# Two graph attention blocks on one core: elus, weight splits and attention rows moved between and beside the passes

## The chip, the cores and the metric

The kernel runs on one core of a Trainium2 chip. The metric is the device time of one execution in microseconds (us). Engines are named as the profile names them: PE is TensorE's matmul, PEld its weight load, DVE is VectorE, ACT is ScalarE, POOL is GpSimd and SP is SyncE, whose queue here only issues DMAs.

## The reference

Two blocks of graph attention (GAT) follow each other over the same 1250 nodes and 20000 edges plus one loop for each node. Each block adds its result to its input and normalizes. Cut to what matters:

```python
def gat_layer(x, W, a_src, a_dst, bias, src, dst, heads, out_c, concat):
    h = (x @ W).reshape(n, heads, out_c)
    al_s = einsum('nhc,hc->nh', h, a_src);  al_d = einsum('nhc,hc->nh', h, a_dst)
    e = leaky_relu(al_s[src] + al_d[dst], 0.2)
    m = segment_max(e, dst)
    ex = exp(e - m[dst])
    z = segment_sum(ex, dst)
    alpha = ex / (z[dst] + 1e-16)
    out = segment_sum(h[src] * alpha[:, :, None], dst)
    out = out.reshape(n, heads * out_c) if concat else out.mean(axis=1)
    return out + bias
# block 0: 768 -> 8 heads x 96,  elu, -> 1 head x 768
# block 1: 768 -> 4 heads x 512, elu, -> 1 head x 768
x = layernorm(x + block0(x));  x = layernorm(x + block1(x))
```

## The kernel before

**Layers and tiles.** The nodes are cut into T = 10 tiles of P = 125. The edges are turned once into a dense matrix `counts` (source tile by all 1250 destinations), so that a head is dense work. There are 14 attention passes, numbered g: 0 to 7 are the heads of block 0's first layer, 8 (`G0`) is block 0's second layer, 9 to 12 (`G1` and on) are the heads of block 1's first layer, 13 (`G2`) its second layer. A head of block 1 is 512 wide and is taken in CC = 4 chunks of 128. A finished piece of h (a head of block 0, or a chunk of block 1) is numbered n: 0 to 7, then 8 to 23.

**One pass.** `maxima(g)` finds the greatest attention score of each node on DVE (L1391, ten times 1.4 us). From it comes `p_b`, a row of 1250 numbers that every partition must hold. In heads that row goes through DRAM: PE turns it (L774), ACT copies it, SP stores it (L518) and loads it back in all partitions (L525, `p_rows` to `p_b`). In second layers PE writes it into all partitions itself (`spread_row`, L765), and ACT and DVE copy it from PSUM. The same holds for the row of source scores (`as_rows`), which the maxima read. Then `weights_of(g)` makes the attention weights, a source tile t at a time: DVE `sub(t)` (L1439), ACT exp (L1093), DVE `mul(t-1)` by the counts (L1454), and, where the weights go to PE as two fp16 halves, ACT `high(t-1)` (L1101) and DVE `low(t-2)` (L1461). PE multiplies the weights with the features (`chunk`, L949 in block 1, with chunk number -1 for the sums z; L877 in second layers). z is inverted and spread over the partitions by `turn_z` (L804), `invert_z`, `spread_z` (L816) and ACT's `z_out` (L1121, tile `zb`).

**The elu of a piece n** is a chain between two engines: DVE `elu_scale` (L1482, from PSUM by `zb`), ACT `elu_exp` (exp L1126, relu L1129), DVE `elu_sum` (L1489), ACT `elu_high` (L1135), DVE `elu_low` (L1496). The two halves stand in `hl_out`, which SP stores to the DRAM scratch `h1s` (L532, L535). `out_free` lets the next piece's `elu_high` write `hl_out` only when the store before has landed (`h1_in_dram`). A few pieces (`h_out`) stay in SBUF.

**Splits.** Block 1's second weight matrix is cast to fp16 halves while block 1's first layer runs: SP loads a piece to `stage` (`late_io`, L568, L561), ACT (L1051) and DVE (L1351) split it (`split_jobs`), and it is stored to `w2b_s`. `LATE_AT` says with which chunk's elu a pair of pieces goes. ACT and DVE both run `split_jobs` in program order with the elus.

**Order.** There is no scheduler: each engine's program is written by hand and semaphores tie them together. In `weights_of(g, beside)`, `beside(t)` is work put between the tiles. In a head of block 0 that is the elu of the head before. In the heads of block 1 it is the features of the head after the next (`head_features` on PE, L693 and L696; `head_high` on ACT, L1221; `head_low` on DVE, L1613), LAG = 3 tiles late. POOL's queue loads what second layers need: h1s back in its turned layout (`load_h1t`, L410, L415) and the weights (`w2b_early`, L478).

## Time and profile before

| | |
|---|---|
| time, median of 3 runs | 1833.71 us (1833.21 to 1836.44) |
| the profiled execution | 1829.33 us, its span 1827.4 us |
| PE | 1437.8 us busy (79%) |
| PEld | 983.3 us (54%) |
| DVE | 1232.0 us (67%) |
| ACT | 566.7 us (31%) |
| POOL | 86.1 us (5%) |
| chain that ended last | PE 54%, DVE 25%, DMA 7%, issue 6%, ACT 5% |
| mean granted TensorE clock | 0.883 of full speed |

Times in the trace count from the span's start. The chain is followed back from the last instruction: at each step to what released it. No engine bounds the whole: PE and DVE take turns, and the shares of DMA and "issue" in the chain are time in which neither worked for it.

### The profile page before, as it was taken

Reading aid. Unit: us, or ns where it says so; the run is one execution under the profiler, and the core shown is the slowest. Engines: PE = TensorE matmul, PEld = TensorE weight load, DVE = VectorE, ACT = ScalarE, POOL = GpSimd, SP = SyncE. Lnnn points to the kernel's source line nnn. Section 1 sums busy time; section 2 is a strip of 40 time slices with the busy share of each in tenths; the row PEclk is TensorE's granted clock in tenths of the full one; section 3 lists DMA queues with packets and bytes.
Section 4 is the critical chain, followed back from the end, with each engine's and each line's share of the span. In section 5 each row is a group of like instructions: output and inputs, shape, how many; then the busy total and the mean of one; then the engine's idle time right before and its main releaser. Section 6 shows DMA issues by size and latency. Waiting matters only on the chain.

```text
span 1827.4 us, 20793 instructions
## 1 busy us (share of the span) xinstructions
PE 1437.8 (79%) x7551; PEld 983.3 (54%) x7551; DVE 1232.0 (67%) x1803; ACT 566.7 (31%) x721; POOL 86.1 (5%) x156
## 2 busy tenths in 40 slices
PE   6898924555555789868989699699897797999697
PEld 3666712332222347756866355355453355888586
DVE  7789849999999766887435573964965731113874
ACT  3244412433343531142012333533534531000420
POOL 6000000000000000000001000000000001000000
PEclk9999967787777779978989899799898698999799
DMA  3245211111111144303334224346336255110032
GB/s 109 57 127 168 77 45 47 38 51 52 52 52 38 38 98 125 107 35 98 108 125 119 85 74 99 75 113 104 86 59 125 24 62 197 60 57 23 0 99 79
DMA packets 98903, 145.78 MB, mean 80 GB/s; under 512 B 55822, under 2 KB 73030, under 8 KB 96104
## 3 DMA queue, kind: packets, MB, share of 16 engines
q1 hardware_dynamic: 87956, 84.97, 19.3%
q0 software_dynamic: 10864, 59.67, 10.6%
q8 instruction: 57, 0.93, 0.2%
q14 instruction: 26, 0.21, 0.0%
HBM read 105.65 MB, written 38.96 MB: 79 GB/s over the span
## 4 chain that ended last, share of the span: by engine, by line
PE 54%; DVE 25%; DMA 7%; issue 6%; ACT 5%; SPq 1%; DVEq 1%; POOL 0%; ACTq 0%; POOLq 0%
PE PS L693 15%; PE PS L877 11%; PE PS L696 7%; DVE ring L1391 7%; PE PS L792 6%; PE PS L949 5%; PE PS L734 4%; DVE ring L1439 3%; DVE areg L1454 3%; DMA stage<-in_L_gnn_W 2%; DVE ring L1454 2%; DMA p_b<-p_rows 1%; DVE hl_out L1496 1%; PE PS L816 1%; DVE ring L1489 1%
## 5 line engine op out<-in xcount | busy, mean ns | idle before, releaser
L949 PE MATMUL PS<-areg,hreg 125*128 125x375 f16 (+1 forms) x1440 | 262.0, 340 | 1.6 <-DVE ring L1482 1.5
L792 PE MATMUL PS<-areg,hreg 125*128 125x375 f32 (+1 forms) x480 | 211.3, 593 | 64.5 <-DVE areg L1454 64.5
L1093 ACT ACTIVATE ring<-ring,al_low 125x1250 f32<-125x1250 f32 x140 | 187.1, 1336 | 178.5 <-DVE ring L1439 177.2
L1439 DVE SCALAR_TENSOR_TENSOR ring<-p_b,al_rest 125x1250 f32<-125x1250 f32 x140 | 211.2, 1517 | 26.8 <-DMA p_b<-p_rows 24.7
L877 PE MATMUL PS<-hreg,areg 125*125 125x385 f16 (+1 forms) x1200 | 207.1, 335 | 19.0 <-DVE areg L1461 19.0
L949 PEld LDWEIGHTS PS<-areg,hreg 125*128 125x128 f16 x1440 | 140.5, 98 | 116.4 <-DVE ring L1482 2.3
L877 PEld LDWEIGHTS PS<-hreg,areg 125*125 125x125 f16 x1200 | 167.2, 140 | 57.0 <-issue 19.4
L792 PEld LDWEIGHTS PS<-areg,hreg 125*128 125x128 f32 x480 | 99.6, 217 | 157.3 <-issue 88.7
L1528 DVE CUSTOM_DVE_ANT_0 wbuf<-PS,wbuf 125x768 bf16<-125x768 f32 x40 | 36.7, 955 | 143.9 <-ACT hreg L1198 117.4
L1454 DVE SCALAR_TENSOR_TENSOR areg<-ring,counts 125x1250 f32<-125x1250 f32 x80 | 116.5, 1456 | 14.6 <-ACT ring L1093 14.6
L1391 DVE CUSTOM_DVE_ANT_0 ring<-wbuf,nomask 125x1250 bf16<-125x1250 f32 x80 | 111.1, 1457 | 18.4 <-DMA wbuf<-as_rows 18.2
L693 PE MATMUL PS<-areg,ring 96*125 96x384 f16 (+1 forms) x560 | 118.9, 330 | 5.6 <-issue 5.4
L734 PE MATMUL PS<-areg 128*125 x528 | 109.6, 351 | 17.0 <-issue 10.0
L693 PE MATMUL PS<-wbuf,xt 128*125 128x512 f16 x360 | 117.2, 396 | 6.8 <-DVE hreg L1613 6.7
L1315 DVE TENSOR_SCALAR areg<-areg,p_b 128x1250 f16 x176 | 95.3, 585 | 25.6 <-PE PS L734 16.4
L774 PE MATMUL PS<-ident,pcol 125*20 125x125 f32 x12 | 4.1, 342 | 129.9 <-DVE pcol L1420 129.9
L693 PE MATMUL PS<-areg,xt 128*125 128x384 f16 (+1 forms) x360 | 88.9, 347 | 16.6 <-DVE hreg L1613 15.8
L1489 DVE SCALAR_TENSOR_TENSOR ring<-ring 128x1250 f32<-128x1250 f32 (+1 forms) x24 | 35.0, 1458 | 98.9 <-ACT ring L1129 98.9
L734 PEld LDWEIGHTS PS<-areg 128*125 x528 | 71.5, 137 | 53.9 <-issue 37.9
L949 PE MATMUL PS<-areg,ones 125*128 125x375 f16 (+1 forms) x240 | 60.8, 401 | 40.3 <-DVE areg L1461 40.3
L693 PEld LDWEIGHTS PS<-areg,ring 96*125 96x125 f16 (+1 forms) x560 | 77.2, 138 | 21.2 <-issue 5.7
L1454 DVE SCALAR_TENSOR_TENSOR ring<-ring,counts 125x1250 f32<-125x1250 f32 x60 | 87.4, 1457 | 0.5
(195 smaller groups left out, 2016.1 us busy)
## 6 DMA issues: line engine op xcount, KB each, us to landing
xt<-x1t POOLq DMA_DIRECT2D x40, 375.0 KB, 3.4
p_b<-p_rows SPq DMA_DIRECT2D x12, 1220.7 KB
hreg<-in_L_gnn_W SPq DMA_DIRECT2D x48, 256.0 KB, 4.8
h1s<-hl_out SPq DMA_DIRECT2D x28, 312.5 KB, 7.2
ring<-h1s POOLq DMA_DIRECT2D x10, 875.0 KB, 4.9
stage<-in_L_gnn_W SPq DMA_DIRECT2D x32, 192.0 KB, 6.7
w2b_s<-arow SPq DMA_DIRECT2D x32, 192.0 KB, 7.5
wbuf<-as_rows SPq DMA_DIRECT2D x8, 610.4 KB
```

What stands on the lines that cost most here:

```text
L693: last = nc.tensor.matmul(o, lhs(k, l), rhs(k, 0, c, w), start=k == 0 and l == 0, stop=k == chunks - 1 and l == 1)
L696: last = nc.tensor.matmul(o, lhs(k, 0), rhs(k, 1, c, w), start=False, stop=False)
L734: last = nc.tensor.matmul(PS[0:P, q, 0:w], oh_dst[:, slot * GRP + k, :], oh_src[:, slot * GRP + k, c:c + w], start=False, stop=False)
L792: last = nc.tensor.matmul(PS[:, bank + q, 0:w], h0[0:P, t, g, :], a32[0:P, t, c:c + w], start=t == 0, stop=t == T - 1)
L877: last = nc.tensor.matmul(PS[0:P, b + i, 0:w], ahl[0:P, la, t, d * P:(d + 1) * P], hl2[0:P, lh, t, c:c + w], start=begin and la + lh == 0, ...
L949: last = nc.tensor.matmul(PS[:, bank + q, 0:w], lhs, ahl[0:P, l, t, c:c + w], start=t == 0 and i == 0, stop=t == T - 1 and i == len(terms) ...
L1093: nc.scalar.activation(ring[0:P, j % 2, :], ring[0:P, j % 2, :], ACT.Exp, bias=al_low[0:P, g % 2, t:t + 1]).then_inc(exp_done, 1)
L1315: nc.vector.tensor_scalar(oh_src[:, slot * GRP + k, :], node_iota, edge_cols[:, bass.ds(g * GRP + k, 1)], None, ALU.is_equal)
L1391: nc.vector.tensor_tensor_reduce(out=junk_[0:P, junk_free(), 0:end - c], in0=row[0:P, c:end], in1=nomask[0:P, t, c:end], scale=1.0, scalar ...
L1439: nc.vector.scalar_tensor_tensor(out=ring[0:P, j % 2, :], in0=p_b[0:P, 0, :], scalar=al_rest[0:P, g % 2, t:t + 1], in1=p_b[0:P, 1, :], op0 ...
L1454: nc.vector.scalar_tensor_tensor(out=to, in0=ring[0:P, j % 2, :], scalar=1.0, in1=counts[0:P, t, :], op0=ALU.min, op1=ALU.mult).then_inc(m ...
L1489: nc.vector.scalar_tensor_tensor(out=ring[0:width, at, :], in0=ring[0:width, at + 1, :], scalar=1.0, in1=ring[0:width, at, :], op0=ALU.min ...
```

## The change

**A, heads of block 0.** The copies of 1/z (`z_out`), the elu's scale, exp, relu, sum and high half come one weights tile later, and its low half moves into the row maxima of the head after, behind the first one (`low_of_head`). **B.** The halves of head 6 stay in `hl_out`, and block 0's second layer reads them there; the load of the first features tile (`load_first`) is issued at the end of the last head's weights and waits no longer for the last heads. **C.** In both second layers PE multiplies tile 0's high half of the weights first and its low half when that is there. **D, first head of block 1.** Both rows are spread by PE as in second layers, in place of their trips through DRAM, and most features of heads 0 and 1 are placed beside the weights (`BESIDE_FIRST`). **E.** Splits stand behind an elu and no more ahead of it, and those of each third chunk stand at tile 5 of the next head's weights. **F, last head of block 1.** The sums' pass (chunk -1) and chunk 0 run together, tile by tile, beside its weights; for that the elu of head 2's last chunk (`ELU_W`) is done inside those weights, in other memory. **G.** POOL issues the loads for block 1's second layer as soon as its weights are stored and the last head's weights are done.

```diff
+        BESIDE_W = 5
+        ELU_W = HA + KB - CC - 1
+        BESIDE_FIRST = [range(5 + t, 6 + t) for t in range(7)] + [range(12, 18), range(18, 20)]
...
+        def late_of(n):
+            return LATE_AT[n - HA] if (n - HA) % CC != CC - 2 else range(0)
...
-        h_out = {HA - 1: h_last[0], HA + KB - 2: h_last[1], HA + KB - 1: h_last[0]}
+        h_out = {HA - 2: hl_out[:, :, :], HA - 1: h_last[0], HA + KB - 2: h_last[1], HA + KB - 1: h_last[0]}
...
@@ POOL @@
             pool.wait_ge(mul_done, T * HA)
-            load_h1t(h1t_a, h1s_0, HA - 1, HA, D1)
+            load_first(h1t_a, h1s_0, HA - 2, HA)
+            load_rest(h1t_a, h1s_0, HA - 2, HA, D1)
...
+            pool.wait_ge(ul_done, ELU_W + 1)
...
+            pool.wait_ge(lo_done, T * HL[G2])
             for k, n, view in w2b_early:
                 pool.dma_start(view, w2b_s[:, k:k + n]).then_inc(w2b_in[0], 16)
+            load_first(h1t_b, h1s_1, KB - 2, HA + KB)
             for k, n, view, tiles in W2B_LATE:
...
@@ SP @@
             store_rows(G1, 2, 1)
-            load_as(G1)
             late_io(LATE[0])
             late_io(LATE[1])
-            row_of_m(G1, lambda: store_rows(G1 + 2, 2, 2))
+            store_rows(G1 + 2, 2, 2)
...
@@ PE, second layers @@
                 for t in range(T):
+                    if t == 0:
+                        pe.wait_ge(hi_done, q0 + 1)
+                        for d in range(4):
+                            tile(0, d, out_of(g, d), True, False, ((0, 0), (0, 1)))
                     pe.wait_ge(lo_done, q0 + t + 1)
...
@@ PE, first head of block 1 (beside the features of head 1) @@
+                    spread_row(al_src[0:P, G1, :], (3, 4, 5), PIECES)
...
+                if t == 4:
+                    pe.wait_ge(m_done, G1 + 1)
+                    spread_row(pcol[0:P, 0, :], (3, 4, 5), PIECES)
+                    spread_row(pcol[0:P, 1, :], (0, 1, 2), PIECES)
...
+                joint = k in (0, HB - 1)
+                for c1 in range(1 if joint else 0, CC):
...
                             chunk(k + 1, -1, t - 1)
+                            if k + 2 == HB:
+                                chunk(k + 1, 0, t - 1)
...
@@ ACT, heads of block 0 @@
-                    if 4 <= t < 7:
-                        z_out(g - 1, CA, [t - 4])
-                    if t == 7:
+                    if 5 <= t < 8:
+                        z_out(g - 1, CA, [t - 5])
+                    if t == 8:
                         elu_exp(g - 1, CA, g - 1, 2)
-                    if t == 9:
+                    if t == 10:
                         elu_high(g - 1, CA, 2)
...
@@ ACT (and DVE alike), heads of block 1 @@
             def elu(n):
-                split_jobs(LATE_AT[n - HA])
                 elu_exp(n, 128, n, 0)
                 elu_high(n, 128, 0)
+                split_jobs(late_of(n))
                 act.wait_ge(ul_done, n + 1)
...
@@ DVE, heads of block 0 @@
+                    if g >= 2:
+                        dve.wait_ge(u_done, g - 1)
+                    maxima(g + 1, lambda t: low_of_head(g - 2) if t == 1 and g >= 2 else None)
...
@@ DVE, heads of block 1 @@
+                def beside(t):
+                    if t >= LAG and k + 2 < HB:
                         head_low(k + 2, t - LAG)
+                    if t == BESIDE_W:
+                        split_jobs(LATE_AT[k * CC + CC - 2])
+                    if k + 2 == HB and t == 4:
+                        dve.wait_ge(chunk_done, ELU_W - HA + 1)
+                        elu_scale(ELU_W, 128, 3 * ((5 * (HB - 2) + CC) % 2), 0)
+                    if k + 2 == HB and t == 6:
+                        elu_sum(ELU_W, 128, 0)
+                    if k + 2 == HB and t == 8:
+                        elu_low(ELU_W, 128, 0)
+                        split_jobs(late_of(ELU_W))
```

What stands where, at three places. First, ACT's queue through the weights of one head of block 0 (`ring` is the buffer of the weights and of the elu, `zb` the spread 1/z). Before:

```order
L1113 ACTIVATE zb<-PS,eps_c 1x375 x2
L1093 ACTIVATE ring<-ring,al_low 125x1250 x4
L1121 ACTIVATE zb<-PS 96x500
L1093 ACTIVATE ring<-ring,al_low 125x1250
L1121 ACTIVATE zb<-PS 96x375
L1093 ACTIVATE ring<-ring,al_low 125x1250
L1121 ACTIVATE zb<-PS 96x375
L1093 ACTIVATE ring<-ring,al_low 125x1250
L1126 ACTIVATE ring<-ring,b1 96x1250
L1129 ACTIVATE ring<-ring,b1 96x1250
L1093 ACTIVATE ring<-ring,al_low 125x1250 x2
L1135 ACTIVATE hl_out<-ring,eps_c 96x1250
```

The same place of the changed kernel:

```order
L1147 ACTIVATE zb<-PS,eps_c 1x375 x2
L1127 ACTIVATE ring<-ring,al_low 125x1250 x5
L1155 ACTIVATE zb<-PS 96x500
L1127 ACTIVATE ring<-ring,al_low 125x1250
L1155 ACTIVATE zb<-PS 96x375
L1127 ACTIVATE ring<-ring,al_low 125x1250
L1155 ACTIVATE zb<-PS 96x375
L1127 ACTIVATE ring<-ring,al_low 125x1250
L1161 ACTIVATE ring<-ring,b1 96x1250
L1163 ACTIVATE ring<-ring,b1 96x1250
L1127 ACTIVATE ring<-ring,al_low 125x1250
L1168 ACTIVATE hl_out<-ring,eps_c 96x1250
```

Five exps and no longer four stand ahead of the first copy of 1/z, and one and no longer two stand behind the elu's exp and relu.

Second, ACT's queue through two elus of block 1's first head (chunks 1 and 2; `stage` is a piece of weights that a DMA brings). Before:

```order
L1083 ACTIVATE row_out<-PS 20x125
L1051 ACTIVATE arow1<-stage 128x384 x2
L1126 ACTIVATE ring<-ring,b1 128x1250
L1129 ACTIVATE ring<-ring,b1 128x1250
L1135 ACTIVATE hl_out<-ring,eps_c 128x1250
L1051 ACTIVATE arow1<-stage 128x384 x2
L1126 ACTIVATE ring<-ring,b1 128x1250
L1129 ACTIVATE ring<-ring,b1 128x1250
L1135 ACTIVATE hl_out<-ring,eps_c 128x1250
```

The same place of the changed kernel, up to the next weights:

```order
L1117 ACTIVATE row_out<-PS 20x125
L1161 ACTIVATE ring<-ring,b1 128x1250
L1163 ACTIVATE ring<-ring,b1 128x1250
L1168 ACTIVATE hl_out<-ring,eps_c 128x1250
L1085 ACTIVATE arow1<-stage 128x384 x2
L1161 ACTIVATE ring<-ring,b1 128x1250
L1163 ACTIVATE ring<-ring,b1 128x1250
L1168 ACTIVATE hl_out<-ring,eps_c 128x1250
L1127 ACTIVATE ring<-ring,al_low 125x1250 x2
```

The split that stood ahead of each elu now stands behind it, and that of the later chunk is gone from between the elu and the weights.

Third, PE's queue at the end of the last head's sums (`ones` gives the sums z, `hreg` holds the features; two rows are three products; a tile has four rows of sums and six of a chunk). Before:

```order
L949 MATMUL PS<-areg,ones 128x375 x2
L949 MATMUL PS<-areg,hreg 128x500
L949 MATMUL PS<-areg,hreg 128x375 x2
L949 MATMUL PS<-areg,hreg 128x500
L949 MATMUL PS<-areg,hreg 128x375 x2
L949 MATMUL PS<-areg,hreg 128x500
L949 MATMUL PS<-areg,hreg 128x375 x2
```

In the changed kernel one tile there is:

```order
L969 MATMUL PS<-areg,ones 128x500
L969 MATMUL PS<-areg,ones 128x375 x2
L969 MATMUL PS<-areg,ones 128x500
L969 MATMUL PS<-areg,ones 128x375 x2
L969 MATMUL PS<-areg,hreg 128x500
L969 MATMUL PS<-areg,hreg 128x375 x2
L969 MATMUL PS<-areg,hreg 128x500
L969 MATMUL PS<-areg,hreg 128x375 x2
L969 MATMUL PS<-areg,hreg 128x500
L969 MATMUL PS<-areg,hreg 128x375 x2
```

Before, chunk 0's ten tiles stood behind all ten tiles of the sums; now each tile's six products for the sums are followed by its nine for chunk 0.

## Rows read from the trace of the kernel before

**Rows 1.** Waits over the span: who waited, for what, us, times, longest.

```profile
DVE ring L1489 <- ACT ring L1129: 98.9, 17, 11.9
ACT arow L1051 <- DMA stage<-in_L_gnn_W: 73.0, 14, 12.0
```

**Rows 2.** Timeline, a head of block 0: start, us, operation, [idle before, releaser].

```profile
455.61 1.46 DVE L1454 SCALAR_TENSOR_TENSOR areg<-ring,counts 125x1250 f32<-125x1250 f32 x1 [1.66 <-ACT ring L1093]
460.71 1.58 DVE L1482 TENSOR_TENSOR ring<-PS,zb 96x500 f32<-96x500 f32 x3 [0.71 <-ACT zb L1121]
463.70 1.34 ACT L1129 ACTIVATE ring<-ring,b 96x1250 f32<-96x1250 f32 x1
```

**Rows 3.** Timeline, DVE in the last head of block 0.

```profile
655.86 1.46 DVE L1454 SCALAR_TENSOR_TENSOR areg<-ring,counts 125x1250 f32<-125x1250 f32 x1 [4.88 <-ACT ring L1093]
```

**Rows 4.** Chain that ended last, between block 0's last two heads.

```profile
620.24 11.93 DMA p_b<-p_rows
```

**Rows 5.** Timeline, start of block 0's second layer.

```profile
679.24 0.52 POOL L410 DMA_DIRECT2D ring<-h1s  x1 [22.33 <-DMA h1s<-hl_out]
689.00 0.87 PE L693 MATMUL PS<-areg,ring 96*125 96x384 f16 x2 [5.39 <-issue]
699.32 0.49 PE L693 MATMUL PS<-areg,ring 96*125 96x384 f16 x2
```

**Rows 6.** Timeline, block 0's second layer: weights and aggregation.

```profile
797.38 1.25 ACT L1101 ACTIVATE areg<-ring 125x1250 f16<-125x1250 f32 x1
801.79 51.93 PE L877 MATMUL PS<-hreg,areg 125*125 125x385 f16 x300 [9.52 <-DVE areg L1461]
829.40 1.46 DVE L1461 TENSOR_TENSOR areg<-ring,areg 125x1250 f16<-125x1250 f32 x1
```

**Rows 7.** Timeline, PE's spread in block 0's second layer, then block 1's first head.

```profile
785.65 6.62 PE L765 MATMUL PS<-ident,pcol 125*128 125x125 f32 x40 [5.45 <-DVE pcol L1420]
1021.58 1.52 DVE L1439 SCALAR_TENSOR_TENSOR ring<-p_b,al_rest 125x1250 f32<-125x1250 f32 x1 [18.16 <-DMA p_b<-p_rows]
1025.83 0.66 PE L693 MATMUL PS<-areg,xt 128*125 128x512 f16 x1 [14.53 <-DVE hreg L1613]
```

**Rows 8.** Timeline, elus of block 1's first head, up to the next weights.

```profile
1118.33 0.27 SPq L525 DMA_DIRECT2D p_b<-p_rows  x1
1121.39 1.46 DVE L1489 SCALAR_TENSOR_TENSOR ring<-ring 128x1250 f32<-128x1250 f32 x1 [9.90 <-ACT ring L1129]
1139.99 1.46 DVE L1489 SCALAR_TENSOR_TENSOR ring<-ring 128x1250 f32<-128x1250 f32 x1 [11.71 <-ACT ring L1129]
1145.30 2.94 DVE L1439 SCALAR_TENSOR_TENSOR ring<-p_b,al_rest 125x1250 f32<-125x1250 f32 x2
```

**Rows 9.** Timeline, DVE in block 1's second and third head.

```profile
1239.89 1.59 DVE L1482 TENSOR_TENSOR ring<-PS,zb 128x500 f32<-128x500 f32 x3 [1.05 <-PE PS L949]
1275.21 2.95 DVE L1439 SCALAR_TENSOR_TENSOR ring<-p_b,al_rest 125x1250 f32<-125x1250 f32 x2
1369.70 1.59 DVE L1482 TENSOR_TENSOR ring<-PS,zb 128x500 f32<-128x500 f32 x3 [1.05 <-PE PS L949]
1385.74 1.59 DVE L1482 TENSOR_TENSOR ring<-PS,zb 128x500 f32<-128x500 f32 x3 [1.42 <-PE PS L949]
1403.06 2.95 DVE L1439 SCALAR_TENSOR_TENSOR ring<-p_b,al_rest 125x1250 f32<-125x1250 f32 x2
```

**Rows 10.** Tile h1s: SP's 21 stores, from their issue to their landing.

```profile
DMA to landing us min/median/max: 3.6/7.1/10.2
```

**Rows 11.** Window, last head's weights: PE (instructions), PEld, DVE, ACT, POOL, clock, DMA share, GB/s.

```profile
1403.00:1448.00 45.00, 22.09 (x60) 7.68 (x61) 43.69 (x34) 27.78 (x23) 0.36 (x1) 0.51 0.30 43
```

**Rows 12.** Timeline, start of block 1's second layer.

```profile
1508.81 0.53 POOL L478 DMA_DIRECT2D hreg<-w2b_s  x1 [105.45 <-DMA w2b_s<-arow]
1528.82 0.87 PE L693 MATMUL PS<-hreg,ring 128*125 128x384 f16 x2 [12.71 <-issue]
1547.19 0.49 PE L696 MATMUL PS<-hreg,ring 128*125 128x384 f16 x2
```

More of the change, by code:

```diff
@@ L872, in second_layer, with tile @@
                 n0 = 0 if g == G0 else T
-                def tile(t, d, b, begin, end):
-                    for la, lh in ((0, 0), (0, 1), (1, 0)):
+                def tile(t, d, b, begin, end, terms=((0, 0), (0, 1), (1, 0))):
+                    for la, lh in terms:
                         for i, (c, w) in enumerate(HALVES):
@@ L1184, in _ @@
                 else:
-                    for t in range(T + 1):
+                    for t in range(T + LAG):
                         activate(t)
@@ L1623, in elu, with beside_first @@
                 dve.wait_ge(ul_done, n + 1)
[L1624 to L1639 removed]
+                split_jobs(late_of(n))
+            head_low(0, 0)
+            maxima(G1, lambda t: head_low(0, (t + 2) // 4) if t in (2, 6) else None)
+            head_low(0, 3)
+            head_low(0, 4)
+            split_jobs(LATE[0])
+            second_row(G1)
+            def beside_first(t):
+                for i in BESIDE_FIRST[t] if t < len(BESIDE_FIRST) else ():
+                    head_low(i // T, i % T)
+                if t == 4:
+                    split_jobs(LATE[1])
+            weights_of(G1, beside_first)
             for k in range(HB):
                 n = HA + k * CC
[L1642 removed]
+                if k >= 1 and n - 1 != ELU_W:
                     elu(n - 1)
```

172 lines of the change are left out of this document (93 added, 79 removed).

## The prediction

> **What bounds the kernel now.** I read the page first: no engine is full, and the chain that ended last goes back and forth between PE and DVE. So the change must be costed stage by stage, and I went to the waits, then to the timeline of each stage that the diff touches. The two largest waits that the change aims at are in [rows 1]: DVE waits 98.9 us in 17 places to sum an elu, because ACT's exp and relu are late, and ACT waits 73.0 us in 14 places for the staged weights which it splits ahead of those two operations. Most of block 1's first layer then hangs on elus that hang on a DMA. The window of the last head's weights shows the other weakness: DVE is busy 43.69 of 45 us, PE only 22.09, at a granted clock of 0.51 of full speed, its lower level of 1.2 GHz [rows 11].
>
> **The change part by part.**
>
> *Heads of block 0 (A).* DVE waits 1.66 us for an exp that stands behind a copy of 1/z, and 0.71 us for the last copy [rows 2]. Both go. A new wait comes: the exp of tile 9 now stands behind the elu's exp and relu, 2 x 1.34 us [rows 2]. DVE's one multiplication per tile covers part of it; by the slots I put it at 1.1 us. Five heads gain 1.66 + 0.71 - 1.1, 1.3 each, some 6.4; I book 5.5, since a low half behind the first maximum may wait a little. Between the last two heads the row p_b comes by a DMA of 11.93 us [rows 4] that SP issues after the sub pass of the head before, which now ends 2.4 us sooner. In the last head the 4.88 us wait [rows 3] shrinks to its new form, 1.1 us: 3.7. **Sum 11.6**, bounds 6 (maxima take it back) and 14.
>
> *Features of block 0's second layer (B).* Before, POOL's load waited 22.33 us for a store, and PE began at 689.00 after 5.39 us idle; its second tile began at 699.32 [rows 5]. Now the first tile's load waits for six heads only, the first tile runs under the last elu, and tile 1 can start near 693.0: 6.3 less the 3.7 booked above, less 0.8 for products at the lower clock. **1.8**, bounds 0 and 4.
>
> *High half first (C).* PE started at 801.79, when DVE's low half was there; ACT's high half ended at 797.38 + 1.25 = 798.6 [rows 6]. But the low half of tile 7 ends at 829.40 + 1.46 = 830.86, so the lows came every (830.86 - 801.79) / 7 = 4.15 us, and PE takes 24 products of 51.93 / 300 = 0.173 us, 4.15 too, waits included [rows 6]. Starting 3.2 us sooner makes PE wait for the lows; only PE's small lag at tile 7 is won, some 0.95 in each of two layers. **1.9**, bounds 0 and 6.4.
>
> *First head's rows by PE (D).* Before: DVE waits 18.16 us for p_b and PE sits idle 14.53 us, and its first products then take 0.66 us, twice the usual, which costs some 2.3 until the clock is back [rows 7]. Now PE pays 30 products for the rows; 20 of them took 6.62 us [rows 7] partly at the lower clock, so I take 7.2 for 30. DVE's subs come up to 40 us sooner but it must also do the features' low halves in between, and PE then waits for the last of those and the last weights: by slots about 5.6. 14.53 + 2.3 - 7.2 - 5.6 = **4.0**. Bounds 0 (the head stays bound by features that DVE and ACT must deliver) and 11.
>
> *Elus of the first head (E).* Waits of 9.90 and 11.71 us before the sums of chunks 1 and 2 [rows 8], both ACT behind stage. With the splits behind the elu they go. An elu is then its own chain: scale 1.58, exp and relu 2.7, sum, high, low 1.46, 1.34, 1.46 [rows 2, 8], with handoffs 8.7 us. Two other things now come last: the load of p_b, issued at 1118.33 [rows 8], lands 11.93 later [rows 4], at 1130.3; and chunk 2's high half must wait for the landing of chunk 1's store (median 7.1, at most 10.2 [rows 10]), after which come 2.9 us of halves and a split of 1.0, which gives 1130 to 1133. The scale of chunk 1 was at 1109.9 (1121.39 less the wait and itself), its low half would end at 1118.6, its store land near 1127. I take weights at 1133.0 where they were at 1145.30: **12.3**, bounds 8 and 15.
>
> *Second head.* Here PE becomes the limit: scales wait 1.05 us for PE, and passes of a chunk come 1385.74 - 1369.70 = 16.04 us apart [rows 9]. Chunk 2's scale would be at 1239.89 + 16.04 = 1255.9, its low at 1264.6, against weights at 1275.21: 10.6, of which PE's features give **10.0**. *Third head.* Chunk 2's scale at 1385.74 waited for PE; + 8.7 = 1394.4 against 1403.06 [rows 9]: **8.7**. Bounds for both together 12 and 21.
>
> *Last head (F).* Counted from the weights' start S (before 1403.06), its last chunk ended when PE fell idle, 1528.82 - 12.71 = 1516.1 [rows 12], S + 113.05. Now one pass of 16.04 moves beside the weights. DVE's weights grow by an elu's three operations (4.5) and splits, 6.8 in all; this elu was hidden under PE before. A tile of sums and chunk 0 is 15 products, 1.60 + 1.07 = 2.7 us, so the last one ends 1.1 us later than before; and as all this stands where the clock was 0.51 [rows 11] and starts only after the elu's scale (tile 4, S + 18.6), I charge 3.9 for products at the lower clock. -16.04 + 6.8 + 1.1 + 3.9: gain **4.2**.
>
> *Start of the last layer (G).* Before, POOL's load of weights was issued at 1508.81 after waiting 105.45, PE stood 12.71 idle, and its first tile ended at 1547.7 [rows 12], 31.1 after 1516.1 by my count from its last sum. Both loads are now issued after the last head's weights, 50 us earlier. The tile took 1547.7 - 1528.8 = 18.9 us, part of it at the lower clock, and I leave it so; the last elu (8.7) fits beside its first chunks, and 2.0 is for the last two chunks, which may wait for it. 31.1 - 20.9 = **10.2**, bounds 6 and 14.
>
> Extra DMAs: none; the splits' loads and stores stay as many, SP's queue is passed by no new one, and the row trips of the first head go (four issues). In the sum they are nothing, for SP is idle beside PE's work; without that cover each would be 0.5.
>
> **Sum.** 11.6 + 1.8 + 1.9 + 4.0 + 12.3 + 10.0 + 8.7 + 4.2 + 10.2 = 64.7. The profiled execution was 1829.33, so 1764.6; the median shown lies 4.4 higher, so **1769.0 us**.
>
> **The rivals.**
>
> *The joint pass stays at the lower clock.* The window's 0.51 [rows 11] may hold through all ten tiles of sums and chunk 0: 5.3 us each instead of 2.7. Starting at S + 18.6 they end at S + 72 instead of S + 55.7: 16 more, 1785. For it: DVE feeds PE a tile each 4.2 us, and PE stood idle between tiles before. Against it: PE's work in that window rises by half. Beside this, the Trainium skill (TensorE: Matmul & The Clock Gate, What's actually happening) says that "the default state is throttled, and activity releases the throttle": by that rule alone the busier pass would come back to full clock, and the sum as made stands.
>
> *Elus bound by the landing of stores.* If a store takes 10.2 and not 7.1 us [rows 10], chunks 1 and 2 of each head wait some 3 more, and SP's queue, which also loads the stage, can add as much: 14 in all, 1783. The Trainium skill (DMA: Bandwidth & Descriptors, Specifications) gives 512 B as the least transfer for full line rate; the stores' rows are shorter. For it: stage loads of up to 12.0 us [rows 1]. Against: from the second head on, PE's 16.04 us per chunk hides it.
>
> *More is won:* no loss to the clock in the last head (3.9), tile 0 of the last layer in 96 products of 0.173 [rows 6], 16.6 us and not 20.9 (4.3), the first head's new wait smaller (3): 1758.
>
> *Slower than before.* The same stores, but late by so much that each elu waits past PE's pass: seven places (chunks 1 and 2 of three heads, chunk 1 of the last). All 64.7 are eaten when each costs 64.7 / 7 = 9.2 more than the pass of 16.04 that covers it: landings from 25.3 us on, where the longest seen is 10.2. At 30 us: 7 x 14 = 98, that is 1867.
>
> *The change does nothing:* PE passes, not elus, bound every head, and each wait removed comes back as idle of the other engine. Against: PE itself is idle at the starts of heads, 14.53 us once [rows 7]. 1834.
>
> **How the numbers follow.** Forecast 0.62 (own range 1760 to 1779), lower clock 0.12, landing 0.10, more 0.08, slower 0.05, nothing 0.03. The range 1753 to 1786 holds the first four cases but for their tails. Faster by over 0.2% 0.92, within 0.2% 0.03, slower 0.05; 0.2% is 3.7 us, about what a measurement of this kernel tells from no change.
>
> **What would show it.** A: waits of 1.66 and 4.88 gone, one near 1.1 at the last multiplication, heads 1.1 us shorter. D: PE's gap of 14.53 gone, subs some 40 us earlier. E: DVE's waits for relu fall from 98.9 to some 50 (2.8 in each of 17), ACT's for stage to under 10. Weights of heads 1, 2, 3 start earlier than the end of the head before by 12.3, 10.0, 8.7. F: clock over 0.6 in the last head's weights. G: PE's idle before the last layer under 3 us. The prediction is wrong if gains of one stage vanish in the next, above all if ACT or DVE queues, now holding more work beside the weights, stretch the weights passes.

## The result, and the profile after

The changed kernel takes 1782.16 us (median of 4, 1780.64 to 1784.34) where the kernel before took 1833.46 beside it: ratio 0.9719, interval 0.9703 to 0.9736. It is faster by 51 us. The forecast was 64.7 less and 1769.0 us; the range 1753 to 1786 holds the result, near its upper end, and the likeliest case's own range of 1760 to 1779 does not. The profiled execution took 1780.64 us, with a span of 1778.8 and a mean granted clock of 0.903.

What each stage gave is read by its landmarks, in both traces from the span's start. The column "gained here" counts what was gained since the landmark above. These are two single traces, so what is due to an accident of either stands in the column too.

| landmark | before | after | gained here | forecast |
|---|---|---|---|---|
| end of block 0's last multiplication by counts | 671.0 | 662.1 | 8.9 (A) | 11.6 |
| first weights of block 0's second layer | 792.96 | 785.05 | -1.0 (B) | 1.8 |
| end of its aggregation over the first five destination tiles (300 products) | 853.7 | 844.9 | 0.9 (C) | 0.95 |
| scale of chunk 0, block 1's first head | 1100.23 | 1088.90 | 2.5 (D) | 4.0 |
| weights of head 1 | 1145.30 | 1127.27 | 6.7 (E) | 12.3 |
| weights of head 2 | 1275.21 | 1250.41 | 6.8 (E) | 10.0 |
| weights of head 3 | 1403.06 | 1371.72 | 6.5 (E) | 8.7 |
| TensorE ends the last chunk | 1516.1 | 1476.6 | 8.2 (F) | 4.2 |
| second tile of the last layer | 1546.9 | 1499.7 | 7.6 (G) | 10.2 |
| end of the span | 1827.4 | 1778.8 | 1.5 (C) | 0.95 |

All steps but B have the sign that was forecast. E gave 20.0 of its 31.0.

The waits over the span (who waited, for what, us, times, longest), against [rows 1]:

```profile
DVE ring L1550 <- ACT ring L1163: 44.7, 16, 2.8
ACT hl_out L1168 <- DMA h1s<-hl_out: 27.6, 5, 11.5
POOL hreg L491 <- DMA w2b_s<-arow: 57.1, 1, 57.1
```

DVE's 98.9 us for the relu are 44.7, and ACT's wait for stage is gone from ahead of the elus. A new line stands in its place: ACT waits 27.6 us for stores of h1s to land, once 11.5 us.

That place is chunk 2 of block 1's first head. ACT's timeline there, then SP's (for SP the second number is the time that the issue itself took), against [rows 8]:

```profile
1111.57 1.34 ACT L1163 ACTIVATE ring<-ring,b 128x1250 f32<-128x1250 f32 x1
1124.40 1.34 ACT L1168 ACTIVATE hl_out<-ring,eps_c 128x1250 f16<-128x1250 f32 x1 [11.50 <-DMA h1s<-hl_out]
...
1106.59 0.27 SPq L539 DMA_DIRECT2D p_b<-p_rows  x1
1106.90 0.38 SPq L546 DMA_DIRECT2D h1s<-hl_out  x1
1107.33 8.98 SPq L549 DMA_DIRECT2D h1s<-hl_out  x1
1116.35 3.26 SPq L582 DMA_DIRECT2D w2b_s<-arow  x1
```

The elu of chunk 2 is through with its relu at 1112.9, but its high half may not overwrite `hl_out` before chunk 1's store is in DRAM. That store stands right behind the load of p_b: its issue alone takes 8.98 us, and the chain of waits has it land 16.99 us after 1107.33. Before, the splits had kept the two further apart: p_b's load was issued at 1118.33 [rows 8] and the same store at 1125.74, 7.4 us behind it, and it landed 9.8 us after its issue.

Block 0's heads. The windows are its heads 2 to 5, by the starts of their weights (window, us, then PE, PEld, DVE, ACT, POOL, clock, DMA share, GB/s); in a fence of its own PE's turn of z in heads 2 and 3, each with the 18 products behind it, and DVE's wait in head 3:

```profile
385.03:434.85 49.82, 27.94 (x91) 15.25 (x91) 48.16 (x55) 20.41 (x20) 0.00 (x0) 0.81 0.16 48
434.85:487.52 52.67, 31.84 (x91) 17.56 (x91) 48.31 (x57) 20.33 (x20) 0.00 (x0) 0.73 0.14 45
487.52:537.35 49.83, 27.94 (x91) 15.25 (x91) 48.17 (x57) 20.45 (x20) 0.00 (x0) 0.81 0.16 48
537.35:589.97 52.62, 31.79 (x91) 17.57 (x91) 48.30 (x55) 20.34 (x20) 0.00 (x0) 0.73 0.15 45
```

```profile
393.93 1.25 PE L817 MATMUL PS<-ident,zb 1*125 1x1 f32 x10
395.11 6.58 PE L805 MATMUL PS<-areg,hreg 125*128 125x500 f32 x18
443.81 2.25 PE L817 MATMUL PS<-ident,zb 1*125 1x1 f32 x10
446.00 9.45 PE L805 MATMUL PS<-areg,hreg 125*128 125x500 f32 x18
458.21 1.46 DVE L1514 SCALAR_TENSOR_TENSOR areg<-ring,counts 125x1250 f32<-125x1250 f32 x1 [1.73 <-ACT ring L1127]
```

Heads take 49.8 and 52.6 us in turn, where they took 50.8 to 51.2 before. The same instructions run in both. In a long head TensorE turns z at its lower level of 1.2 GHz (2.25 us, and 1.25 at 2.4 GHz), the products behind it take 9.45 us and not 6.58, the copies of 1/z come late, and an exp stands behind them: the wait of 1.66 us that A was to remove [rows 2] is back, as 1.73.

Start of block 0's second layer, against [rows 5]:

```profile
674.45 0.84 PE L706 MATMUL PS<-areg,ring 96*125 96x384 f16 x2
687.30 0.88 PE L706 MATMUL PS<-areg,ring 96*125 96x384 f16 x2 [2.17 <-DMA ring<-h1s]
698.50 0.49 PE L706 MATMUL PS<-areg,ring 96*125 96x384 f16 x2
```

The second tile begins 12.0 us sooner than before (687.30 for 699.32), but it starts at the lower clock, as the first had before; it takes 11.2 us where the tile then took 7.8, and the third (707.12 before) is 8.6 ahead.

Last head and last layer, against [rows 11, 12]: the window of its weights, then PE around the sums and chunk 0, then PE and POOL at the last layer.

```profile
1371.72:1416.72 45.00, 27.95 (x139) 13.71 (x137) 44.47 (x37) 29.59 (x26) 1.06 (x2) 0.85 0.33 52
```

```profile
1390.37 3.31 PE L969 MATMUL PS<-areg,hreg 125*128 125x500 f16 x9 [7.51 <-DVE wbuf L1542]
1396.37 1.23 PE L969 MATMUL PS<-areg,ones 125*128 125x500 f16 x6
1397.44 1.77 PE L969 MATMUL PS<-areg,hreg 125*128 125x500 f16 x9
1416.29 1.24 PE L969 MATMUL PS<-areg,ones 125*128 125x500 f16 x6 [3.63 <-DVE areg L1521]
...
1481.53 0.87 PE L706 MATMUL PS<-hreg,ring 128*125 128x384 f16 x2 [4.93 <-issue]
```

```profile
1469.95 0.53 POOL L491 DMA_DIRECT2D hreg<-w2b_s  x1 [57.11 <-DMA w2b_s<-arow]
1472.91 0.53 POOL L417 DMA_DIRECT2D ring<-h1s  x1
```

The clock in the weights is 0.85, not 0.51: of the rows shown only the first tile's products are slow (3.31 us for nine, later 1.77). PE still idles 4.93 us at the last layer, since POOL's loads wait until 1469.95 for the last weight pieces to be in DRAM.

### The profile page after: what moved, and what is told of

Same layout as the page of the kernel before. It is cut to its first block, busy times and chain, and to the rows that moved or that the text cites. A ratio compares the mean times of both kernels' runs of the same rounds, so it can differ in the third digit from the quotient of the medians.

```text
span 1778.8 us, 20916 instructions
## 1 busy us (share of the span) xinstructions
PE 1432.1 (81%) x7610; PEld 982.4 (55%) x7610; DVE 1232.7 (69%) x1806; ACT 567.8 (32%) x726; POOL 87.2 (5%) x156
## 4 chain that ended last, share of the span: by engine, by line
PE 49%; DVE 27%; issue 9%; DMA 8%; ACT 5%; DVEq 1%; POOL 1%; SPq 0%; ACTq 0%; POOLq 0%
PE PS L706 13%; PE PS L890 11%; DVE ring L1448 7%; PE PS L709 7%; PE PS L969 5%; DVE ring L1499 4%; DVE areg L1514 4%; PE PS L747 4%; DMA h1s<-hl_out 4%; DVE ring L1514 3%; PE PS L805 3%; PE PS L778 1%; DVE areg L1521 1%; ACT ring L1127 1%; PE PS L697 1%
## 5 line engine op out<-in xcount | busy, mean ns | idle before, releaser
L969 PE MATMUL PS<-areg,hreg 125*128 125x375 f16 (+1 forms) x1440 | 265.8, 342 | 9.2 <-DVE wbuf L1542 7.5
L805 PE MATMUL PS<-areg,hreg 125*128 125x375 f32 (+1 forms) x480 | 205.5, 577 | 53.8 <-DVE areg L1514 53.8
L1514 DVE SCALAR_TENSOR_TENSOR areg<-ring,counts 125x1250 f32<-125x1250 f32 x80 | 116.4, 1455 | 11.9 <-ACT ring L1127 11.8
L1448 DVE CUSTOM_DVE_ANT_0 ring<-wbuf,nomask 125x1250 bf16<-125x1250 f32 x80 | 111.5, 1455 | 18.9 <-DMA wbuf<-as_rows 18.6
L706 PE MATMUL PS<-areg,ring 128*125 128x384 f16 (+1 forms) x520 | 112.5, 334 | 2.3 <-DMA ring<-h1s 2.2
L1521 DVE TENSOR_TENSOR areg<-ring,areg 125x1250 f16<-125x1250 f32 x60 | 86.9, 1452 | 0.0
L1231 ACT ACTIVATE hreg<-PS 125x768 f16<-125x768 f32 x20 | 16.2, 810 | 221.0 <-PE PS L706 221.0
L706 PEld LDWEIGHTS PS<-areg,ring 128*125 128x125 f16 (+1 forms) x520 | 72.5, 140 | 17.5 <-DMA ring<-h1s 2.5
## 6 DMA issues: line engine op xcount, KB each, us to landing
hreg<-in_L_gnn_W SPq DMA_DIRECT2D x48, 256.0 KB, 4.7
```

Of the source, the lines that this page charges most:

```text
L706: last = nc.tensor.matmul(o, lhs(k, l), rhs(k, 0, c, w), start=k == 0 and l == 0, stop=k == chunks - 1 and l == 1)
L805: last = nc.tensor.matmul(PS[:, bank + q, 0:w], h0[0:P, t, g, :], a32[0:P, t, c:c + w], start=t == 0, stop=t == T - 1)
L969: last = nc.tensor.matmul(PS[:, bank + q, 0:w], lhs, ahl[0:P, l, t, c:c + w], start=t == 0 and i == 0, stop=t == T - 1 and i == len(terms) ...
L1448: nc.vector.tensor_tensor_reduce(out=junk_[0:P, junk_free(), 0:end - c], in0=row[0:P, c:end], in1=nomask[0:P, t, c:end], scale=1.0, scalar ...
L1514: nc.vector.scalar_tensor_tensor(out=to, in0=ring[0:P, j % 2, :], scalar=1.0, in1=counts[0:P, t, :], op0=ALU.min, op1=ALU.mult).then_inc(m ...
L1521: nc.vector.tensor_tensor(ahl[0:P, 1, t, :], ring[0:P, 2 + j % 2, :], ahl[0:P, 0, t, :], ALU.subtract).then_inc(lo_done, 1)
```

## The experiments

Each ran beside the kernel before on its own chip; the kernel before varied from 1827.7 to 1839.3 us between them, so ratios are compared, and inside a kernel the distances between landmarks.

**Part A alone**, on the kernel before:

```diff
-                    if 4 <= t < 7:
-                        z_out(g - 1, CA, [t - 4])
+                    if 5 <= t < 8:
+                        z_out(g - 1, CA, [t - 5])
...
-                    maxima(g + 1)
+                    maxima(g + 1, lambda t: low_of_head(g - 2) if t == 1 and g >= 2 else None)
```

> The kernel before with part A alone (copies of 1/z and elu one tile later, low half in the next maxima). Theory 1 (the gain of A is real in a head whose TensorE clock rises early, and is eaten in a head where it stays at its lower level through the turn of z): periods of block 0's heads alternate between 49.8 and 52.7 us as in the changed kernel, the last head begins some 2.5 us sooner, and the whole gains 6 to 10 us, nearly all of it behind head 6. Rival (something else of the change, such as the stores kept in SBUF, disturbs every second head): all periods 49.8 to 50.0, a gain of 11 to 15 us.

Measured: 0.9964 (0.9947 to 0.9981), 1823.65 for 1827.68. The ratio makes the gain 6.6 us and the medians make it 4.0, against 6 to 10 expected. Weights begin at 335.24, 385.15, 437.98, 487.83, 540.52, 590.37: the alternation is there without any other part, so A's order is enough for it. Theory 1 holds, with one miss: the last head began 0.8 us later from the first one's start than before and not 2.5 sooner, since here three of the heads are long ones.

**Part E alone**, on the kernel before:

```diff
             def elu(n):
-                split_jobs(LATE_AT[n - HA])
                 elu_exp(n, 128, n, 0)
                 elu_high(n, 128, 0)
+                split_jobs(late_of(n))
...
+                    if t == BESIDE_W:
+                        split_jobs(LATE_AT[k * CC + CC - 2])
```

> The kernel before with part E alone (splits behind an elu, those of each third chunk beside the next weights). Theory 1 (the elus of heads 0 to 2 were late by the stage loads, and what limits them next is the store of h1s behind the load of p_b): a gain of 18 to 26 us; DVE's waits for ACT's relu fall from 98.9 to about 45, ACT waits 10 us or more for the landing of a store in head 0. Rival (the gain at the starts of heads came from D and F, elus are bound by PE): a gain under 8 us.

Measured: 0.9893 (0.986 to 0.9927), 19.6 us. Its waits:

```profile
DVE ring L1501 <- ACT ring L1134: 47.6, 17, 2.8
ACT hl_out L1140 <- DMA h1s<-hl_out: 22.2, 5, 11.2
```

Both signs of Theory 1. From the first head's first weights to the second's it is 116.0 us where it was 123.7, then 122.1 for 129.9 and 120.5 for 127.9: E gives 7 to 8 us a head by itself, about what it gives in the changed kernel. It is the largest part.

**Part F undone**, in the changed kernel:

```diff
-                joint = k in (0, HB - 1)
+                joint = k == 0
...
-                            if k + 2 == HB:
-                                chunk(k + 1, 0, t - 1)
...
-                if k >= 1 and n - 1 != ELU_W:
+                if k >= 1:
                     elu(n - 1)
```

> The changed kernel without part F: the last head's sums and chunk 0 stand behind its weights again and the elu of head 2's last chunk is done after the weights. Theory 1 (the joint pass ran at the full clock and won 8 us, not the 4 forecast): 8 us slower than the changed kernel, near 1790. Rival (most of the 8 us are won by the earlier loads and the splits, not by the joint pass): within 3 us of the changed kernel, 1779 to 1785.

Measured: 0.9775 (0.9759 to 0.9791), 1785.68. The scale of chunk 3 comes 114.8 us after the head's weights begin, 105.0 in the changed kernel: the joint pass wins 9.9 us there. But the last layer's weights come only 2.7 us later (290.1 for 287.5 us). Here POOL's load of weights is issued at 1473.01, 13 us before PE is through with the last chunk, and PE has no gap and no slow start:

```profile
1473.01 0.53 POOL L491 DMA_DIRECT2D hreg<-w2b_s  x1 [47.73 <-DMA w2b_s<-arow]
...
1485.86 0.49 PE L706 MATMUL PS<-hreg,ring 128*125 128x384 f16 x2
```

So of F's 9.9 us some 7 are given back, as PE's 4.93 us of idle and a start at the lower clock: F is worth 2.7 us in the traces, not the 8.2 of its line in the table. By the trace the rival is nearer; the ratios put the step at 0.26 to 0.56% (against the next run, and against the changed kernel's own 0.9719), which lies between the two.

**The store ahead of p_b's load**, in the changed kernel's SP queue:

```diff
                 if k + 1 < HB:
-                    row_of_m(G1 + k + 1)
+                    row_of_m(G1 + k + 1, lambda: store_h1(n + 1, h1s_1, 128, k * CC + 1))
```

> The changed kernel with one edit in SP's queue: the load of p_b for the next head is issued behind the store of chunk 1's halves and no longer ahead of it. Theory 1 (that store stands behind 8 to 9 us of issue because the 1.2 MB load is just ahead of it, and the next high half waits for its landing): the 11.5 us wait of ACT in head 0 falls under 3, the waits of 2 to 4 us in heads 1 and 2 go, weights begin 8, 3 and 2 us sooner: 10 to 13 us in all, about 1770. Rival (the DMA engines are loaded and the order does not matter): the store issues fast but p_b lands as much later, no change within 2 us.

Measured: 0.9749 (0.9733 to 0.9766), no gain. ACT's wait in head 0 fell to 2.58 us, and DVE waits for p_b instead, which landed 17.3 us after its issue at 1108.29:

```profile
1116.85 1.34 ACT L1169 ACTIVATE hl_out<-ring,eps_c 128x1250 f16<-128x1250 f32 x1 [2.58 <-DMA h1s<-hl_out]
...
1125.61 2.95 DVE L1500 SCALAR_TENSOR_TENSOR ring<-p_b,al_rest 125x1250 f32<-125x1250 f32 x2 [5.94 <-DMA p_b<-p_rows]
```

Weights come 36.2 us after chunk 0's scale, 38.4 in the changed kernel. Theory 1 fell: the order only says which of the two lands late.

**The changed kernel again**, for another chip.

> The changed kernel itself, to stand on the same chip as the others of this set. All theories: 0.970 to 0.974 of the kernel before; block 0's heads alternate between periods of 49.8 and 52.6 us again, perhaps in another order.

Measured: 0.9721 (0.969 to 0.9752). The alternation is there in the other order: 52.8, 49.8, 52.7, 49.8, 52.7. It is not the only pattern that this order of work shows. In the runs "no transfer behind p_b's load" and "the last weight pieces sooner" below, neither of which touches block 0, most heads take neither time but 51.2 us, and with part F undone one does. In those the turn of z takes 2.25 us and the 18 products behind it 8.0 us, between the 6.58 and the 9.45 of the other two. So the length of a head follows the moment at which the clock rises: ahead of the turn (49.8), shortly behind it (51.2) or later (52.7).

**No transfer behind p_b's load**, on top of the order above:

```diff
+                if k + 1 < HB:
+                    late_io(LATE_AT[k * CC + 1])
+                    late_io(LATE_AT[k * CC + 2])
```

> The changed kernel with p_b's load behind chunk 1's store, as in the run before, and besides that the stores and loads of the splits of chunk 1 behind the store of chunk 2, so that no other transfer is issued right behind p_b's. Theory 1 (p_b took 17 us instead of 12 because four transfers were issued right behind it): p_b lands 12 us after its issue, weights of head 1 begin 36.2 - 5 = 31.5 us after the first scale instead of 38.4 as changed, weights of heads 2 and 3 some 2.5 us sooner each, 8 to 11 us less than the changed kernel. Rival (something else of the queue or the copy in all partitions takes the time): p_b still lands after 16 us or more, gain under 3 us.

Measured: 0.9736 (0.9703 to 0.977), no gain. Weights begin at 1129.82, p_b issued at 1111.06: over 18 us. What follows the load is not what slows it; of what this set varied, the store just ahead of it is left.

**A long filler on TensorE**, in the changed kernel, after heads 1 to 6 of block 0:

```diff
                 aggregate_0(g)
+                if 1 <= g < HA - 1:
+                    pe.wait_ge(zb_done, 3 * g)
+                    for i in range(90):
+                        nc.tensor.matmul(PS[0:P, 6, 0:P], ident[0:P, 0:P], ident[0:P, 0:P], start=True, stop=True)
```

> The changed kernel with 90 extra products of TensorE (about 12 us, results unused, into a bank that is free) in the gap after each of heads 1 to 6 of block 0. Theory 1 (every second head is 2.8 us longer only because TensorE is still at its lower clock when it turns z and makes the next tiles): all heads take 49.8 us, the clock in them is over 0.9, and the first weights of block 0's second layer begin 5 to 8 us sooner. Rival (the gap's end, in which TensorE waits 4 us for the first weights, sets the clock back anyway): periods as before or all 52.6 us, no gain, or a loss of some us.

Measured: 0.9852 (0.982 to 0.9883), 24 us slower than the changed kernel's ratio. I had mis-sized it: the 90 products take 19.81 us, more than the gap, so the turn of the row and with it the first exp of each head come late. The clock in the heads is 0.91 to 0.97, over 0.9 as expected. The filler, the first six products behind it and the turn of z in one head, then the latter two in two later heads:

```profile
426.63 19.81 PE L844 MATMUL PS<-ident 125*125 125x125 f32 x180
449.72 3.15 PE L806 MATMUL PS<-areg,hreg 125*128 125x500 f32 x6 [3.17 <-DVE areg L1519]
452.80 2.25 PE L818 MATMUL PS<-ident,zb 1*125 1x1 f32 x10
...
502.46 3.95 PE L806 MATMUL PS<-areg,hreg 125*128 125x500 f32 x6 [3.17 <-DVE areg L1519]
506.33 1.25 PE L818 MATMUL PS<-ident,zb 1*125 1x1 f32 x10
...
555.16 2.34 PE L806 MATMUL PS<-areg,hreg 125*128 125x500 f32 x6 [3.17 <-DVE areg L1519]
557.43 1.25 PE L818 MATMUL PS<-ident,zb 1*125 1x1 f32 x10
```

The six products take 2.3 us at the higher clock and 4.5 at the lower. Behind the filler and the same wait of 3.17 us they are slow in part in four heads of five (3.15 to 4.51 us) and fast in one (2.34), and the turn of z is slow in three of those five heads and fast in two. So a filler ahead of the turn of the row does not make the heads alike either. Whether a shorter one there would gain is not shown: with this one even the heads with a fast turn take 52.7 us.

**Part C alone**, on the kernel before:

```diff
+                    if t == 0:
+                        pe.wait_ge(hi_done, q0 + 1)
+                        for d in range(4):
+                            tile(0, d, out_of(g, d), True, False, ((0, 0), (0, 1)))
```

> The kernel before with part C alone (in both second layers tile 0's high half of the weights first). Theory 1 (the lows come no faster than TensorE uses them, so only its small lag at the end is won): 0.9 us in each layer, 1.9 in all, which the interval may not tell from nothing; in the profile the aggregation starts 3 us earlier and ends 0.9 earlier. Rival (the whole earlier start is kept): 3 us in each layer, 6 in all.

Measured: 0.9983 (0.9963 to 1.0003), which does not tell it from nothing. In its trace the aggregation begins 5.8 us after the first weights (8.8 before) and ends 59.9 after them (60.8 before): the start is 3 us sooner, and 0.9 is kept. In the last layer DVE reads the first result 47.15 us after the first weights, for 48.59 before: 1.4 kept. The rival fell. Block 0's heads, which this run leaves in the order of before, show that the clock can take time from that order too: two of them take 55.2 and 55.0 us, with a turn of z of 2.25 us.

**A short filler**: 8 products behind the turn of the row, in the 4.0 us in which TensorE waits for a head's first weights.

```diff
                     turn_m(g + 1)
+                if 1 <= g < HA - 1:
+                    if g >= 2:
+                        pe.wait_ge(zb_done, 3 * (g - 1))
+                    for i in range(8):
+                        nc.tensor.matmul(PS[0:P, 6, 0:P], ident[0:P, 0:P], ident[0:P, 0:P], start=True, stop=True)
                 aggregate_0(g)
```

> The changed kernel with 8 extra products of TensorE (16 in the trace, 3.5 us at the lower clock, results unused) in the 4.0 us in which TensorE waits for the first weights of heads 1 to 6 of block 0. Theory 1 (a head is 2.8 us longer when the clock has not risen by the turn of z; work that starts 4 us sooner raises it sooner): all these heads take 49.8 us, turn of z 1.25 us and not 2.25, block 0's second layer 3 to 8 us sooner, the whole near 0.969 of before. Rival (the phase at which the clock rises does not follow TensorE's own work so closely): heads of 49.8 and 52.7 us in some order as before, no gain.

Measured: 0.9699 (0.9667 to 0.9731). Its first heads (windows), and on PE the filler and the turn of z in the third of them, the slowest, and in the fourth:

```profile
336.43:386.28 49.85, 31.27 (x107) 18.39 (x107) 48.19 (x57) 20.67 (x20) 0.00 (x0) 0.84 0.15 48
386.28:436.11 49.83, 30.19 (x107) 17.80 (x107) 48.18 (x56) 20.67 (x20) 0.00 (x0) 0.84 0.16 48
436.11:486.02 49.91, 32.80 (x107) 19.44 (x107) 48.23 (x57) 20.37 (x20) 0.00 (x0) 0.77 0.15 48
```

```profile
436.42 3.57 PE L844 MATMUL PS<-ident 125*125 125x125 f32 x16
445.07 1.31 PE L818 MATMUL PS<-ident,zb 1*125 1x1 f32 x10
492.81 1.25 PE L818 MATMUL PS<-ident,zb 1*125 1x1 f32 x10
```

All five heads from the first one's weights on are short, 49.8 to 49.9 us, and from there to the second layer's weights it is 445.5 us where the changed kernel takes 449.9. The third shows how near it was: its first six products still took 4.50 us, the lower clock, and the rise came just ahead of the turn. In nine traces of the same order without the filler at most three of five heads are short. The mean granted clock is 0.907 to 0.910 in all four runs of this kernel, 0.896 to 0.903 in the eight of the changed one. So the alternation is the clock's, and the filler is the likely cure, shown in one trace. It is the fastest version that computes everything, by ratio, though its interval overlaps the changed kernel's.

**p_b's load from ACT's queue**, in the changed kernel:

```diff
+                    if c == 1 and k + 1 < HB:
+                        act.wait_ge(m_stored, 16 * rows(G1 + k + 1))
+                        act.wait_ge(sub_done, T * (G1 + k + 1))
+                        act.dma_start(p_b[0:P], p_rows[G1 + k + 1].partition_broadcast(P)).then_inc(pb_in, 16)
```

> The changed kernel with p_b's load for heads 1 to 3 of block 1 issued from ScalarE's queue behind its chunk 1 elu and no longer from SyncE's. Theory 1 (the load, 12 us, and the store of h1s, 7 us, run one after another because they are in one queue, in either order): store lands 7 us and p_b 12 us after their issue, weights of head 1 start 30 to 32 us after the first scale instead of 38.4, those of heads 2 and 3 2 to 4 us sooner, in all 8 to 12 us. Rival (both use the same DMA engines, which are the limit): store and load end at the same time as before, gain under 3 us.

Measured: 0.9748 (0.9714 to 0.9781). SP's store is issued in 0.36 us now, and lands as late: up to 16.6 us, ACT's longest wait 10.9. The long issue has only moved on to the next transfer of SP's queue, 7.19 us. A common queue is not what makes the store late.

**The last weight pieces sooner**, in the changed kernel:

```diff
+        LATE_AT[KB - 4:] = [LATE[KB - 1], range(0), range(0), range(0)]
...
+                if k + 1 == HB:
+                    split_jobs(LATE[KB - 2])
```

> The changed kernel with the last two pairs of weight pieces split one step sooner (behind the last head's weights, and with its chunk 0). Theory 1 (TensorE idles 4.9 us at the start of the last layer, and then starts at the lower clock, because the last piece is in DRAM only at 1469.9 us): POOL's early loads are issued 12 to 20 us sooner, the idle time is gone, 5 to 7 us in all. Rival (the last layer's start hangs on the load of h1s or on the last elu): under 2 us.

Measured: 0.9729 (0.9699 to 0.9759), no gain. PE's idle at the last layer falls from 4.93 to 2.35 us and its first products are fast, but chunk 3 comes 1.4 us later, and POOL's loads then wait for the stores of h1s:

```profile
1479.97 0.54 POOL L418 DMA_DIRECT2D ring<-h1s  x1 [12.55 <-DMA h1s<-hl_out]
```

From the last head's weights to the last layer's it is 286.4 us, 287.5 in the changed kernel. The rival is right.

**Half of p_b's bytes**, in the changed kernel, heads 1 to 3 of block 1:

```diff
+                if g > G1:
+                    sp.dma_start(p_b[0:P, 0:1], p_rows[g, 0:1].partition_broadcast(P)).then_inc(pb_in, 16)
+                    return
```

> The changed kernel with the load of p_b for heads 1 to 3 of block 1 cut to one of its two rows of 1250 numbers, so half its bytes (the other row keeps its old content: part of the computation of those heads is changed). Theory 1 (load and store share the DMA engines whatever queue or order they have, and the elu of chunk 2 waits for the sum of both): the load takes some 6 us less, ACT's wait for the landing in head 0 falls from 11.5 to 4 to 6 us, weights of head 1 begin 5 to 7 us sooner, those of heads 2 and 3 2 to 4 sooner each; in all 8 to 12 us. Rival (the store itself, rows of 250 bytes, takes 17 us when a stage load is beside it): the wait stays over 9 us, gain under 3 us.

Measured: 0.9697 (0.9672 to 0.9722). This kernel leaves out the load of one of p_b's two rows, so that its results in heads 1 to 3 are wrong.

```profile
1118.89 1.34 ACT L1171 ACTIVATE hl_out<-ring,eps_c 128x1250 f16<-128x1250 f32 x1 [4.30 <-DMA h1s<-hl_out]
...
1106.98 0.27 SPq L540 DMA_DIRECT2D p_b<-p_rows  x1
1107.29 0.38 SPq L549 DMA_DIRECT2D h1s<-hl_out  x1
1108.13 3.18 SPq L552 DMA_DIRECT2D h1s<-hl_out  x1
```

The wait is 4.30 and not 11.50, the store's issue 3.18 and not 8.98. Weights of head 1 come 32.0 us after the first scale (38.4), those of heads 2 and 3 62.35 us after theirs (66.0 and 64.2): 6.4 + 3.6 + 1.8 = 11.8 us sooner. By ratio it is 4 us, less than the trace, with intervals of 0.25% on either side; in its profile three of block 0's heads are long ones, where the changed kernel's has two. The rival fell. So it is the bytes of the load that the store waits for, whatever their order or queue: with half of them it lands at most 10.7 us after its issue, with all of them 17.0. That what the two share is the transfer engines fits, and no run here separates them from the memory behind them.

## Why the prediction was right, and where it missed

**Direction and range** held, and at most stages the wait that was to go did go. The total was 48.6 in the traces for 64.7 forecast, so a quarter is missing, and 1782.16 lies outside the likeliest case's own range. It lies next to the 1783 of the second rival, elus bound by the landing of stores, which was given 0.10. That rival's mechanism came, and cost 11.0 us (E). That its number was met to within 1 us is partly luck: it had spread 14 us evenly over chunks 1 and 2 of all heads and over SP's queue, while A, B, D and G fell short by another 9.6 us and F and C gave 4.5 more than forecast.

**E, the step that failed.** The prediction put the weights behind head 0 at 1133.0 by taking the landing of chunk 1's store from the median of 7.1 us [rows 10] and p_b's load from one of 11.93 [rows 4], side by side. Yet its own times, 1118.33 for the load's issue and 1118.6 for the end of the low half, start the two together, where the trace of before had 7.4 us between them. In flight at once, the store took 17.0 us, near the sum of the two, 19.0. The half load shows that it is the load's bytes; order and queue do not matter. The miss is 12.3 - 6.7 = 5.6 us in head 0. In heads 1 and 2 the same store cost 5.05 and 3.23 us of DVE's wait ahead of the last low half, 1.41 being normal, so 3.6 and 1.8 more than normal, where 3.2 and 2.2 were missing. "From the second head on, PE's 16.04 us per chunk hides it" was only partly true: these 3.6 and 1.8 it did not hide.

**A, mis-sized by the clock.** The new wait for the last exp was 1.20 us, forecast 1.1, and the short heads of 49.8 us are what was worked out from 51.1. But two of five heads were 52.6. The prediction took TensorE's clock in block 0's heads as it was. Before, the turn of z took 1.25 us in each of these heads, so the higher level was there by then, and 2.25 us only in the last head; in the shorter heads the rise falls now ahead of that turn, now behind it, and in the trace with the short filler always ahead. Over heads 1 to 5 A gave 0.5 us instead of 5.5. How much of that is chance shows in the other traces: the same five heads take 253.7 to 257.8 us in the nine with A's order and no filler, and 255.2, 256.0 and 264.2 in the three without A. The last two steps gave more than forecast, 2.65 for the earlier load of p_b and 6.5 in the last head (forecast 2.4 and 3.7), where the same clock was on the good side: its turn of z had taken 2.25 us before and took 1.57. Block 0's first weights began 0.7 later, which is nothing of A's, and makes up the 8.9.

**B** should have given 1.8 and gave -1.0. The second tile began 12.0 us sooner, 3.1 more than A's 8.9, but it began slow: 3.4 us lost at the lower clock, for which 0.8 was charged. Another 0.7 is lost between the third tile and the layer's weights, and for that no cause is shown.

**C** was right in its mechanism, that DVE's lows set the pace and the 3 us sooner are not kept: 0.9 in the first of the two layers and 1.5 in the second, for 0.95 each. C alone shows 0.9 and 1.4.

**D** gave 2.5 for 4.0. PE's gap at its start is gone, but the wait for the last weights is 7.36 us where 5.6 was put, and the first pair after it is at the lower clock (2.27 us for six products that take 1.23 later):

```profile
1062.61 2.27 PE L969 MATMUL PS<-areg,ones 125*128 125x500 f16 x6 [7.36 <-DVE areg L1521]
1067.04 1.23 PE L969 MATMUL PS<-areg,ones 125*128 125x500 f16 x6
```

D was not run by itself, so its 2.5 is a reading of landmarks only.

**F** was forecast at 4.2 and its line gave 8.2, of which only 2.7 last beyond the start of the next layer, as undoing it showed. Most of the charge of 3.9 us for the lower clock was not due: the clock was 0.85, with 0.51 in the same window before. The Trainium skill (TensorE: Matmul & The Clock Gate, What's actually happening) says that activity releases the throttle. This trace agrees: the window holds 139 of PE's entries, where the slow one held 60. The first rival, a joint pass at the lower clock, fell.

**G** gave 7.6 for 10.2. PE's idle did not fall under 3 us as said: it was 4.93, where the sum allowed 2.0 for waits, and the first tile took 18.2 us, again with a slow start. The forecast had also read the end of that tile too late. It has 96 products, and the row at 1547.19 [rows 12] is already of the second, whose first row is:

```profile
1546.86 0.49 PE L693 MATMUL PS<-hreg,ring 128*125 128x384 f16 x2
```

The tile thus took 18.0 us and not 18.9; the error stands in both terms of the difference and nearly cancels. The part that hangs on the last pieces could not be won by splitting them sooner.

**The other rivals.** Slower than before needed landings of 25.3 us; the longest was 17.0. Of "more is won" one term came, the loss to the clock in the last head that was not there (3.9), and not the others. "No change" did not come.

## What to carry to other kernels

Two transfers that stood 7 us apart in the trace before met once the wait between them was gone: price a transfer by its time alone plus that of what will be in flight with it, not by its median. In a pass that lets TensorE idle every time, moving its work by 1 or 2 us can change which side of the clock's rise a critical product falls on, and one trace then tells little of what such a move is worth. A few unused products in the wait just ahead put it on the good side in all heads of the one trace that had them. A gain ahead of a load that is issued late is given back at that load: look for the latest issue behind a stage before booking the stage's gain.

## What the runs showed of the hardware

In block 0's heads the same products took one of three times, 6.58, 8.0 or 9.45 us for 18 of them, by when the granted clock rose, and the heads 49.8, 51.2 or 52.7 us. After 19.81 us of steady products and a wait of 3.17 us, the next six took from 2.34 us (2.4 GHz) to 4.51 us (1.2 GHz) in heads of the same trace; after 3.2 to 3.6 us of products placed inside the wait of 4.0 us, the turn of z was fast in each of six heads (1.25 to 1.31 us), although in two of them the six products ahead of it were still slow (4.50 and 4.23 us). An issue on SP's queue took 8.98 us behind a load into all 125 partitions. When that load was issued from another engine's queue, the same issue took 0.36 us and the next one on SP's 7.19, and the store landed no sooner (17.0 and 16.6 us). With half the bytes in the load it landed after 10.7 us at most.
